# Attention products of a head pair: four key tiles in two visits instead of four

**Profiler page.** How to read it: one execution, slowest core, us unless ns; L and a number is a source line. 1 busy time by engine, 2 the same in 40 slices (tenths; PEclk the granted TensorE clock), 3 DMA queues, 4 the chain that set the end, 5 groups by cost and what they waited for, 6 DMA issues and landing times.

```text
span 1608.1 us, 30011 instructions
## 1 busy us (share of the span) xinstructions
PE 1571.4 (98%) x7604; PEld 1067.8 (66%) x7604; DVE 1229.5 (76%) x3035; ACT 855.8 (53%) x1930; POOL 487.6 (30%) x598
## 2 busy tenths in 40 slices
PE   7999999999999999999999999999979999999997
PEld 6866656656666666666566566666647887888886
DVE  6898998888988988988989988889884543444413
ACT  3456666666666666666666666666643331222211
POOL 0154444444443443444444444444410000000000
PEclk9999999999999999999999999999999999999999
DMA  7232222212222222222212222222232301010000
GB/s 232 85 102 64 87 69 63 92 62 67 89 62 74 82 62 73 82 62 80 75 62 92 64 64 91 62 69 87 89 91 74 82 22 53 1 52 0 26 1 26
DMA packets 107920, 111.52 MB, mean 69 GB/s; under 512 B 36720, under 2 KB 79856, under 8 KB 107888
## 3 DMA queue, kind: packets, MB, share of 16 engines
q1 hardware_dynamic: 107600, 110.32, 22.4%
q10 hardware_dynamic: 288, 0.79, 0.2%
HBM read 63.81 MB, written 13.63 MB: 48 GB/s over the span
## 4 chain that ended last, share of the span: by engine, by line
PE 95%; DVE 3%; issue 1%; ACT 1%; DMA 0%; DVEq 0%; SPq 0%; ACTq 0%
PE banks L470 16%; PE banks L371 16%; PE banks L456 15%; PE banks L373 15%; PE banks L372 15%; PE banks L479 3%; PE banks L448 2%; PE banks L445 2%; PE banks L449 2%; PE banks L447 2%; PE banks L446 2%; PE banks L392 1%; PE banks L491 1%; PE banks L501 1%; PE banks L382 1%
## 5 line engine op out<-in xcount | busy, mean ns | idle before, releaser
L725 ACT ACTIVATE prob_t<-banks 128x512 f32<-128x512 f32 x512 | 307.3, 601 | 272.2 <-PE banks L456 265.4
L841 POOL TENSOR_TENSOR w_neg<-below,w_neg 128x256 f32<-128x256 f32 x396 | 350.1, 884 | 324.5 <-DVE below L916 319.4
L1152 DVE TENSOR_REDUCE negmax<-banks 128x1 f32<-128x512 f32 x512 | 348.4, 681 | 90.7 <-PE banks L373 90.7
L744 ACT ACTIVATE prob<-banks,negmax 128x512 f32<-128x512 f32 x512 | 354.4, 692 | 115.4 <-DVE negmax L1152 115.3
L456 PEld LDWEIGHTS banks<-ident,prob 128*128 128x128 f32 x2048 | 238.7, 140 | 199.3 <-ACT prob L744 100.7
L456 PE MATMUL banks<-ident,prob 128*128 128x128 f32 x2048 | 317.0, 277 | 2.1 <-ACT prob_t L725 2.0
L470 PE MATMUL banks<-prob_t,c_now 128*64 128x512 f32 x1024 | 275.5, 616 | 3.8
L371 PE MATMUL banks<-kv_lo,qe_hi 128*128 (+1 forms) x512 | 243.4, 475 | 2.0 <-DVE qe_lo L874 1.9
L373 PE MATMUL banks<-kv_hi,qe_hi 128*128 (+1 forms) x512 | 202.6, 396 | 0.0
L372 PE MATMUL banks<-kv_hi,qe_lo 128*128 (+1 forms) x512 | 201.2, 393 | 0.0
L920 DVE TENSOR_TENSOR w_pos<-w_pos,above 128x256 f32<-128x256 f32 x462 | 190.7, 413 | 2.3
(11 more groups left out here) (123 smaller groups left out, 2213.2 us busy)
## 6 DMA issues: line engine op xcount, KB each, us to landing
m_now<-m_all SPq DMA_DIRECT2D x64, 512.0 KB, 3.0
inv_sum<-inv_row SPq DMA_DIRECT2D x128, 128.0 KB, 3.0
w_in<-w_ffn_dram SPq DMA_DIRECT2D x66, 128.0 KB, 2.7
dq<-w_out SPq DMA_DIRECT2D x66, 128.0 KB, 2.5
c_now<-c_rows SPq DMA_DIRECT2D x64, 128.0 KB, 2.4
dq_in<-dq SPq DMA_DIRECT2D x22, 256.0 KB, 2.8
wn_in<-wq_nope_dram SPq DMA_DIRECT2D x16, 256.0 KB, 2.7
wv_now<-wv_upT_dram SPq DMA_DIRECT2D x64, 64.0 KB, 2.0
```

The costliest lines, as they stand in the source:

```text
L725: act.activation(m["prob_t"][:, u, s, :, t * P:(t + 1) * P], bank(4 + tau % 2).rearrange("p (j q) -> p j q", j=TB), ACT.Copy).then_inc(pro ...
L744: act.activation(m["prob"][:, tau, :], bank(tau % 4), ACT.Exp, bias=m["negmax"][:, tau:tau + 1], accum_out=m["rowsum"][:, u, tau:tau + 1]) ...
L841: pool.tensor_tensor(m["w_neg"][:, :], m["below"][:, i, :], m["minus1"][:, :] if i == 0 else m["w_neg"][:, :], ALU.add).then_inc(pool_step, 1)
L1152: dve.tensor_reduce(m["negmax"][:, tau:tau + 1], bank(tau % 4), AX_X, ALU.max, negate=True).then_inc(max_done, 1)
```

**Old kernel.**

- time, median of 3 runs: 1613.69 us (1612.18 to 1616.01)
- profiled execution: span 1608.1 us
- TensorE busy: 1571.4 us (98%)
- TensorE weight loads: 1067.8 us (66%)
- VectorE busy: 1229.5 us (76%)
- ScalarE busy: 855.8 us (53%)
- GpSimd busy: 487.6 us (30%)
- chain that ended last: TensorE 95%, VectorE 3%
- of it, attention products (L470): 16% of the span

**Reference program.**

```python
    q = (q_c @ Wq_up.T + bq_up).reshape(b, s, NH, Q_HEAD).transpose(0, 2, 1, 3)
...
    scores = jnp.einsum('bhqd,bhkd->bhqk', q, k) / np.sqrt(Q_HEAD)
    attn = jax.nn.softmax(scores, axis=-1)
    o = jnp.einsum('bhqk,bhkv->bhqv', attn, v)
    out = jnp.einsum('bhsv,Hv->bsH', o, Wo) + bo
...
    x = x + _layernorm(attention(_layernorm(x)))
    x = x + _layernorm(ffn(_layernorm(x)))
```

**Patch.** The products of key tile 0 stood behind the transposes of round 5, those of tiles 1 and 2 between the score product and the transposes of rounds 6 and 7, and those of tile 3 at the same place of round 1 of the next step. Now tiles 0 and 1 stand behind the transposes of round 6, and tiles 2 and 3 in round 1 of the next step, before its transposes. After the loop the same holds for the next-to-last pair. The products themselves and their semaphores are the same.

```diff
                     if tau == 1 and not (isinstance(n, int) and n < 2):
-                        attend(n - 2, u, TB - 1)
-                    if tau >= 6 and not first:
-                        attend(n - 1, 1 - u, tau - 5)
+                        attend(n - 2, u, 2)
+                        attend(n - 2, u, 3)
                     if not (first and tau < 4):
                         transposes(k - 4, (tau + 4) % 8)
-                    if tau == 5 and not first:
+                    if tau == 6 and not first:
                         attend(n - 1, 1 - u, 0)
+                        attend(n - 1, 1 - u, 1)
...
-            attend(NP - 2, 0, TB - 1)
+            attend(NP - 2, 0, 2)
+            attend(NP - 2, 0, 3)
```

**After the run.** Run time went down by 2.4%.

| | before | after |
|---|---|---|
| time, median of 4 | 1612.93 us (1608.06 to 1616.01) | 1573.24 us (1570.90 to 1576.15) |
| ratio | | 0.9762, 95% interval 0.9732 to 0.9792 |
| span of the profiled execution | 1608.1 us | 1569.2 us |
| one pair of the loop, by TensorE's timeline | 17.08 us | 16.53 us |
| the same, mean of the pairs between 300 and 1100 us | 17.08 us | 16.51 us |

The account below looks back on a forecast made before the run. TensorE was taken to bound the attention stage; 0.60 us for joined tiles plus 0.05 us for the first tile, over 62 pairs, gives 40 us, less 2 us of waits: 1613.7 - 38 = 1576 us, range 1565 to 1595.

Parts of the forecast that it names:

- TensorE bounds the stage: In the attention stage, TensorE is the bound: busy 98% of the whole span, one head pair taking 17.08 us.
- A further tile costs 0.86 us where a visit of its own costs 1.16 us: On TensorE, joining a tile to a visit saves 0.30 us; two are joined in each pair, 0.60 us.
- The first tile gains 0.05 us: On TensorE, about 0.05 us a pair, as the first tile no longer closely follows VectorE's addition to the output sum.
- 2 us are handed back by waits: VectorE's normalisation waits up to 0.9 us for the later last tile; 2 us come off the gain for such waits.
- VectorE does not become the bound: VectorE's 1.4 us a pair of waiting for score products exceeds the 0.65 us saved, so it should not bind.
- Slower, at 1626 us: Four rounds without a visit and a delayed round-1 chain add 0.8 us waiting a pair: 1626 us; slower chance 0.05.

**Why the prediction was right, and which terms were off.**

The forecast was 1576 us, range 1565 to 1595; measured were 1573.24 us, down from 1612.93 us.

The main cause: each time TensorE goes to the half-width products of the attention and back, it loses 0.30 to 0.35 us that no product fills, and TensorE's sequence set the time of a pair. Four such visits a pair became two. Shown by the runs: parting only the two tiles of round 6, which nothing on another engine waits for, gave 1586.50 us, and the mean pair took 16.65 us, 0.31 us more than in the one whose tiles are joined and whose queries' low part comes earlier (16.34 us); TensorE waits for the queries in neither. In the timeline the parted tiles took 0.30 us more. With every product left in its round and the transposes put between the two tiles of both visits, the kernel took 1604.71 us, most of the way back to 1612.93.

The sum of a pair: 0.61 us less for two borders, 0.13 us less for the earlier start of the first tile, 0.16 us more for a new wait; that is 0.58, against 17.08 - 16.51 = 0.57 us measured in the mean of the loop.

- **TensorE bounds the stage.** Right for the kernel before. In the changed kernel it is so only in part: TensorE is 98% busy by the page, and yet making the queries' low part earlier on VectorE, with TensorE's instructions as they are, shortened a pair by 0.17 us.
- **A further tile costs 0.86 us where a visit of its own costs 1.16 us, so 0.60 us go per pair.** Right. The double visit held TensorE 1.87 us against 1.01 us for one tile, a difference of 0.86 us. That price had been read from the four tiles in a row after the loop (3.65 us), and it held in the loop.
- **The first tile gains 0.05 us by standing farther from the addition to the output sum.** Right in kind, too small. Its products started 0.66 us after the start of the transposes before and 0.53 us after, a gain of 0.13 us; before, they started 0.15 us after VectorE's addition ended. With the queries' wait out of the way a pair took 16.34 us, 0.74 us less than before, of which 0.61 us are the borders.
- **2 us are handed back by waits.** Too small. VectorE did wait 0.85 us for the last tile, as forecast, but this made the low part of the next queries late, and the price came at the score product of round 0, which waited 0.16 us for it in the mean. Making that low part ahead of one row maximum gave 1564.50 us: the hand-back was about 9 us, not 2.
- **VectorE does not become the bound, since its 1.4 us of waiting exceed the 0.65 us saved.** This step failed in part. VectorE's total work has room, but its wait had moved to the last key tile, and from there its work ran 11.0 us with hardly a pause to the low part of the queries. In the changed kernel a cycle closes through both engines: last key tile, normalisation, VectorE's work, queries' low part, rounds 0 and 1 of TensorE. With the two tiles of round 1 merely put behind its transposes the kernel took 1586.86 us. With only those two tiles parted by the transposes it took 1604.89 us, as much as with all four parted, because that split lies in the cycle in full. With all four tiles in one visit it took 1578.20 us, although that saves one more border: the score product of round 4 then came 0.62 us later, waiting for the second head's queries.
- **Slower, at 1626 us, if four rounds without a visit let TensorE run into the exponentials.** It did not happen: in the changed kernel the score product of round 3 follows the start of the transposes by 0.36 us (0.35 us before), that of round 6 by 0.36 us too, and that of round 4 follows the expansion by 0.69 us (0.68 us before).

The size: 0.57 us in each of 62 pairs are 35 us, and 35.1 us were measured from the first to the last expansion. The rest up to 39 us is for the most part the varying start of the stage. That the total came within 3 us of the forecast is in part luck: the first tile's gain was forecast 0.08 us a pair too small (5 us) and the hand-back about 8 us too small, and the start of the stage lay 2.9 us earlier in the changed kernel's profiled execution.

What goes with the border is seen in the weight loads of the changed kernel, round 1:

```profile
796.34 0.19 PEld L373 LDWEIGHTS banks<-kv_hi,qe_hi 128*128 128x128 f32 x1
796.89 0.20 PEld L470 LDWEIGHTS banks<-prob_t,c_now 128*64 128x64 f32 x4 [0.37 <-issue]
...
798.76 0.42 PEld L456 LDWEIGHTS banks<-ident,prob 128*128 128x128 f32 x4 [0.81 <-issue]
```

The weights of the score product were loaded 0.23 us ahead of it (load 796.34, product 796.57). At both ends of the visit the next load starts together with its own product (796.89 and 798.76): it is not drawn ahead over the border. The Trainium skill, page "TensorE: Matmul & The Clock Gate", part 3, "The mechanism", says that a weight load is pulled ahead of running products when it goes to other rows of the array or to the background buffer; these rows agree for the score products and show the pull-ahead missing where the width changes from 128 to 64 columns and back. A change of number format isn't needed for that: at 798.76 the products ahead and the transposes behind are both fp32. That the late load makes the lost time, and that the width makes the late load, was not tested.

**What to carry to other kernels.**

Where TensorE sets the time and goes back and forth between two kinds of products, try to group those of one kind. Read the price of a visit as the period of a round with it less the period without it (1.16 us here), and that of a further piece from any place where several already stand in a row (0.86 us); the difference is the border. Then follow the next busiest engine round by round, for its slack is only worth something where it comes before the thing that the bound engine reads next. After such a change look at each first product behind a semaphore, since a wait of 0.1 to 0.2 us shows as a later start and not as idle time in the page, and may be had back by reordering one instruction of the other engine.

**What the runs showed of the hardware.**

- Going over to half-width fp32 products and back costs TensorE 0.30 us with a score product (fp32r) ahead and transposes (fp32) behind (1.16 us for the visit, 0.86 us for a further tile). Parting two tiles by transposes costs 0.30 us in round 6 (2.92 against 2.62 us) and 0.35 us in round 1. All this is at a granted clock of 1.00, the level of 2.4 GHz.
- A wait that ends before the running product's recorded end is not listed as idle. In the changed kernel the transposes at 793.26 are recorded until 793.86 and the score product starts at 793.73, so no idle time stands before it, although it came 0.12 us late. Over the loop such waits are 0.16 us a pair while the page gives TensorE 98% busy, and removing them took 9 us off the kernel.
